# Biases added on VectorE, the last super's masked gathers left out, edge features loaded from ScalarE's queue, and one tile of K|V rows in every eight supers fetched from ScalarE's queue

**Profiler page.** How to read it: one execution, slowest core, us unless ns; L and a number is a source line. 1 busy time by engine, 2 the same in 40 slices (tenths; PEclk the granted TensorE clock), 3 DMA queues, 4 the chain that set the end, 5 groups by cost and what they waited for, 6 DMA issues and landing times.

```text
span 2106.1 us, 37800 instructions
## 1 busy us (share of the span) xinstructions
PE 1599.5 (76%) x10024; PEld 1289.2 (61%) x10024; DVE 1006.6 (48%) x2244; ACT 438.4 (21%) x1194; POOL 1573.3 (75%) x1675
## 2 busy tenths in 40 slices
PE   6997777877777777777777777778777777777775
PEld 3666666666666666566666566566666565666664
DVE  5454544444444444454455455445444444544443
ACT  3442111112112111112112121111111121111111
POOL 7767777777777777777777777777777777777775
PEclk9999877677777778777787777777777777777776
DMA  7523333333333333333333333333333333333332
GB/s 176 136 74 86 95 94 89 94 89 94 94 88 93 94 89 94 92 89 93 93 90 94 93 93 89 93 94 93 88 93 88 94 93 91 90 93 94 87 87 64
DMA packets 240690, 197.28 MB, mean 94 GB/s; under 512 B 146758, under 2 KB 212506, under 8 KB 240462
## 3 DMA queue, kind: packets, MB, share of 16 engines
q0 software_dynamic: 53248, 106.54, 19.9%
q1 hardware_dynamic: 186675, 89.62, 16.2%
q10 hardware_dynamic: 664, 0.13, 0.1%
HBM read 179.67 MB, written 16.42 MB: 93 GB/s over the span
## 4 chain that ended last, share of the span: by engine, by line
SPq 45%; DMA 18%; issue 17%; POOL 8%; PE 8%; DVE 3%; ACTq 0%; ACT 0%; POOLq 0%; DVEq 0%
DMA out<-out_win 18%; SPq L315 16%; SPq L308 9%; SPq L312 9%; POOL acc L407 7%; SPq L324 6%; SPq L298 4%; PE bank_pair L884 4%; DVE out_win L789 2%; PE bank_pair L881 2%; POOL kv L407 1%; PE wide L868 1%; SPq L323 0%; PE bank_pair L938 0%; DMA attr<-in_edge_attr 0%
## 5 line engine op out<-in xcount | busy, mean ns | idle before, releaser
L407 POOL DMA_INDIRECT acc<-kv_table,idx_slot x1200 | 1132.7, 944 | 375.8 <-issue 361.2
L407 POOL DMA_INDIRECT kv<-kv_table,idx_slot x384 | 362.3, 943 | 117.7 <-issue 114.9
L789 DVE TENSOR_TENSOR out_win<-wide,x_win 128x64 f32<-128x64 f32 x208 | 46.7, 225 | 838.7 <-DMA out<-out_win 788.2
L930 PE MATMUL wide<-ident,attr 128*128 128x128 f32 x832 | 188.6, 367 | 235.5 <-DMA attr<-in_edge_attr 233.2
L938 PE MATMUL bank_pair<-w_edge,attrT 128*128 128x128 f32 x1664 | 361.7, 385 | 0.0
L938 PEld LDWEIGHTS bank_pair<-w_edge,attrT 128*128 128x128 f32 x1664 | 310.2, 279 | 73.8 <-issue 73.8
L988 PE MATMUL wide<-msg,onehot 128*64 128x64 f32 x1664 | 157.6, 245 | 224.4 <-DVE msg L769 223.7
L973 PE MATMUL bank_pair<-q_win,onehotT 128*128 128x128 f32 x1664 | 299.0, 340 | 0.2 <-issue 0.2
L988 PEld LDWEIGHTS wide<-msg,onehot 128*64 128x64 f32 x1664 | 127.8, 153 | 265.4 <-issue 234.7
L973 PEld LDWEIGHTS bank_pair<-q_win,onehotT 128*128 128x128 f32 x1664 | 286.8, 259 | 0.4 <-issue 0.4
L930 PEld LDWEIGHTS wide<-ident,attr 128*128 128x128 f32 x832 | 120.0, 181 | 264.6 <-DMA attr<-in_edge_attr 213.1
(11 more groups left out here) (100 smaller groups left out, 1350.8 us busy)
## 6 DMA issues: line engine op xcount, KB each, us to landing
attr<-in_edge_attr SPq DMA_DIRECT2D x208, 256.0 KB
acc<-kv_table,idx_slot POOLq DMA_INDIRECT x1200
q_win<-q_table SPq DMA_DIRECT2D x416, 16.0 KB
x_win<-in_x SPq DMA_DIRECT2D x416, 16.0 KB
out<-out_win SPq DMA_DIRECT2D x416, 16.0 KB
kv<-kv_table,idx_slot POOLq DMA_INDIRECT x384
kv_table<-kvq_out SPq DMA_DIRECT2D x10, 560.0 KB
q_table<-kvq_out SPq DMA_DIRECT2D x10, 280.0 KB
```

The lines of the kernel that those rows point to most:

```text
L407: pool.indirect_dma_start(kv[k][:, t, :], None, kv_table, bass.IndirectOffsetOnAxis(idx_slot[k][:, t:t + 1], 0)).then_inc(kv_gathered[k], 16)
L930: last = nc.tensor.transpose(attrT_ps[:, g, :], attr[s].rearrange("p h g f -> p (h g f)")[:, 2 * g * F:2 * (g + 1) * F], ident[:])
```

**Timings so far.**

- median of 3 executions: 2107.15 us (2106.9 to 2107.59)
- the profiled execution's own time: 2107.94 us
- its span: 2106.1 us
- busy: TensorE, weight load: 1599.5 us (76%), 1289.2 us (61%)
- busy: VectorE, ScalarE, GpSimd: 1006.6 us (48%), 438.4 us (21%), 1573.3 us (75%)
- 60 to 115 us: TensorE, VectorE, ScalarE busy: 55.00, 23.87, 23.01 us
- 165 to 2106 us, for 208 supers: 9.33 us each

**Reference program.**

```python
h = jnp.maximum(_layernorm(x, axis=-1), 0.0)       # x: 12500 x 64, f32
Qh = (h @ WQ + bQ).reshape(n, H, D)                # H = 8, D = 8
Kh = (h @ WK + bK).reshape(n, H, D)
Vh = (h @ WV + bV).reshape(n, H, D)
Eh = (edge_attr @ WE + bE).reshape(-1, H, D)       # 212500 edges
score = Kh[src] * Qh[dst] * inv_sqrt_d * Eh
score = jnp.exp(jnp.clip(score.sum(-1, keepdims=True), -5.0, 5.0))
msg = Vh[src] * score
out = x + jax.ops.segment_sum(msg, dst, num_segments=n).reshape(n, H * D)
```

**Modification.**

- The biases of K, V and Q are added by VectorE while it evicts the projected rows; ScalarE evicted them before, and two matmuls per pair added the biases.
- The last super, which overlaps the one before it, is laid out so that its repeated edges fill whole tiles; three of its eight tiles are not gathered.
- The edge features are loaded from ScalarE's queue, two supers ahead. SyncE reads two window bases with one call and without a bounds check.
- In two slots of sixteen (11 and 4), tile 7 is not gathered by GpSimd from the second round on. ScalarE reads its 128 row numbers into registers, 16 in each of eight supers, and issues a DMA of one row for each, in three parts between its other work.

```diff
+REPEATED = OVERLAP - (G - 1) * P
+LAST_TILES = [(G - 1) * HALVES] + list(range(1, G * HALVES, HALVES))
...
+ROW_SLOTS = [11, 4]
+ROW_TILE = TILES - 1
+PARTS = UNROLL // len(ROW_SLOTS)
+ROWS = P // PARTS
+ROW_PARTS = [(0, 5), (5, 10), (10, ROWS)]
...
-            eng.dma_start(rows[FULL - lead:GP, GQ - 1, :], arr[TAIL:E].rearrange("(r e) -> r e", e=GROUP)).then_inc(loaded, 16)
+            with nc.allow_non_contiguous_dma("the repeated edges by column"):
+                eng.dma_start(rows[FULL - lead:GP - 1, GQ - 1, :].rearrange("r (p g) -> r p g", g=G),
+                              arr[TAIL:E - GROUP].rearrange("(o g p) -> o p g", o=1, g=G)).then_inc(loaded, 16)
+            eng.dma_start(rows[GP - 1:GP, GQ - 1, :], arr[E - GROUP:E].rearrange("(r e) -> r e", e=GROUP)).then_inc(loaded, 16)
...
+        def load_attr(eng, first_edge, s):
+            eng.dma_start(attr[s].rearrange("p h g f -> p h (g f)"),
+                          edge_attr[bass.ds(first_edge, SUPER), :].rearrange("(h p g) f -> p h (g f)", h=HALVES, g=G)
+                          ).then_inc(attr_loaded[s], 16)
+
+        def load_last_attr(eng, s):
+            eng.dma_start(attr[s][:, 0, :, :], edge_attr[TAIL:E - GROUP, :].rearrange("(g p) f -> p g f", p=P)).then_inc(attr_loaded[s], 16)
+            eng.dma_start(attr[s][:, 1, :, :].rearrange("p g f -> p (g f)"),
+                          edge_attr[E - GROUP:E, :].rearrange("(p g) f -> p (g f)", g=G)).then_inc(attr_loaded[s], 16)
+
+        def looped_tiles(k):
+            return [t for t in range(TILES) if k not in ROW_SLOTS or t != ROW_TILE]
...
-                return [sp.value_load(base_i[0:1, bass.ds(HALVES * sup + h, 1)], min_val=0, max_val=N - WINDOW) for h in range(HALVES)]
+                return nc.values_load_multi_w_load_instructions(
+                    base_i[0:1, bass.ds(HALVES * sup, HALVES)], engines=(mybir.EngineType.SP,), min_val=0, max_val=N - WINDOW,
+                    skip_runtime_bounds_check_because="clamped to 0 .. N - WINDOW on VectorE")[1]
...
-            def loads(sup, first_edge, k, store, first=False):
+            def loads(sup, k, store, first=False):
                 s = k % 2
                 if store:
                     done = window_bases(sup - STORE_LAG)
                     store_window(sup - STORE_LAG, s, 0, done[0], first)
                 base = window_bases(sup)
-                sp.wait_ge(attrT_done, sup - 1)
-                load_attr(first_edge, s)
...
-            def gather(sup, k, slot_used):
+            def gather(sup, k, slot_used, cols=range(TILES)):
                 pool.wait_ge(idx_staged, sup + 1 - EARLY)
                 if slot_used:
                     pool.wait_ge(msg_done, sup + 1 - UNROLL)
 
                 pool.sem_inc(gather_begun, 1)
-                for t in range(TILES):
+                for t in cols:
                     pool.indirect_dma_start(kv[k][:, t, :], None, kv_table,
                                             bass.IndirectOffsetOnAxis(idx_slot[k][:, t:t + 1], 0)).then_inc(kv_gathered[k], 16)
...
-                with pool.Fori(1, NITER) as i:
+                with pool.Fori(1, NITER - 1) as i:
                     for k in range(UNROLL):
-                        gather(UNROLL * i + k, k, True)
+                        gather(UNROLL * i + k, k, True, looped_tiles(k))
+                for k in range(UNROLL - 1):
+                    gather(NSUPER - UNROLL + k, k, True, looped_tiles(k))
+                gather(NSUPER - 1, UNROLL - 1, True, LAST_TILES)
...
-            def keep_rows(c):
-                s = c % 2
-                if c >= 2:
-                    act.wait_ge(kv_stored[s], 32 * (c // 2))
-                    act.wait_ge(q_stored[s], 32 * (c // 2))
-                for a in range(PAIRS):
-                    pair = FIRST_PAIR[c] + a
-                    act.wait_ge(rows_done, pair + 1)
-                    nc.scalar.copy(kvq_out[:, s, 2 * a:2 * a + 2, :],
-                                   node_ps[pair % NODE_BUFS][0:NP, :, 0:3 * F]).then_inc(rows_copied, 1)
...
-            for c in range(NALL + 3):
+            for c in range(NALL + 2):
                 if c < NALL:
                     square(c)
                 if 1 <= c <= NALL:
                     root(c - 1)
-                if 2 <= c <= NALL + 1:
+                if c >= 2:
                     keep_hT(c - 2)
-                if c >= 3:
-                    keep(c - 3)
             nc.scalar.activation(warm_col[:], eps_col[:], ACT.Exp).then_inc(table_warm, 1)
 
-            def turned(sup, k, slot_used):
+            for s in range(2):
+                load_attr(act, s * SUPER, s)
...
+            def turned(sup, k, slot_used, ahead=True, last=False):
                 act.wait_ge(attrT_done, sup + 1)
                 if slot_used:
                     act.wait_ge(e_done, sup - 1)
                 nc.scalar.copy(attrT[k % 2][:], attrT_ps).then_inc(attrT_copied, 1)
+                if last:
+                    load_last_attr(act, k % 2)
+                elif ahead:
+                    load_attr(act, (sup + 2) * SUPER, k % 2)
...
+            def load_row_idx(sup, n):
+                act.dma_start(row_idx[n][:], src[bass.ds(sup * SUPER + GROUP, GROUP)].rearrange("(o e) -> o e", o=1)).then_inc(row_idx_loaded[n], 16)
+
+            def row_numbers(i, k, first, final):
+                n, part = k // PARTS, k % PARTS
+                if n == 0 and not first:
+                    sup, loads = UNROLL * i + ROW_SLOTS[0], i
+                elif n == 1 and not final:
+                    sup, loads = UNROLL * (i + 1) + ROW_SLOTS[1], i + 1
+                else:
+                    return []
+                if part == 0:
+                    act.wait_ge(row_idx_loaded[n], 16 * loads)
+                    act.sem_inc(fetch_begun, 1)
+                    act.wait_ge(msg_done, sup - UNROLL + 1)
+                    act.sem_inc(fetch_begun, 1)
+                numbers = row_idx[n][:, part * ROWS * G:(part + 1) * ROWS * G].rearrange("o (p g) -> o p g", g=G)[:, :, G - 1]
+                return nc.values_load_multi_w_load_instructions(
+                    numbers, engines=(mybir.EngineType.Activation,), min_val=0, max_val=N - 1,
+                    skip_runtime_bounds_check_because="src holds row numbers of x")[1]
+
+            def fetch_rows(k, nodes, part_of):
+                n, row = k // PARTS, k % PARTS * ROWS
+                for r in range(*part_of) if nodes else []:
+                    act.dma_start(kv[ROW_SLOTS[n]][row + r:row + r + 1, ROW_TILE, :], kv_table[bass.ds(nodes[r], 1), :]
+                                  ).then_inc(rows_fetched[n], 16)
+
+            def load_next_row_idx(i, k):
+                if k == 0:
+                    load_row_idx(UNROLL * (i + 1) + ROW_SLOTS[1], 1)
+                if k == PARTS:
+                    load_row_idx(UNROLL * (i + 1) + ROW_SLOTS[0], 0)
...
+                with act.Fori(1, NITER - 1) as i:
                     for k in range(UNROLL):
                         turned(UNROLL * i + k, k, True)
+                        load_next_row_idx(i, k)
+                        nodes = row_numbers(i, k, False, False)
+                        fetch_rows(k, nodes, ROW_PARTS[0])
                         weights(UNROLL * i + k - 1, False)
+                        fetch_rows(k, nodes, ROW_PARTS[1])
                         carry_on(UNROLL * i + k - 1)
+                        fetch_rows(k, nodes, ROW_PARTS[2])
...
+            def keep_rows(c):
+                s = c % 2
+                if c >= 2:
+                    dve.wait_ge(kv_stored[s], 32 * (c // 2))
+                    dve.wait_ge(q_stored[s], 32 * (c // 2))
+                for a in range(PAIRS):
+                    pair = FIRST_PAIR[c] + a
+                    dve.wait_ge(rows_done, pair + 1)
+                    nc.vector.tensor_tensor(kvq_out[:, s, 2 * a:2 * a + 2, :], node_ps[pair % NODE_BUFS][0:NP, :, 0:3 * F],
+                                            b_kvq[0:NP, None, :].to_broadcast([NP, 2, 3 * F]), ALU.add).then_inc(rows_copied, 1)
+
+            def keep_edges(j):
+                if j in SLOT_AT and 2 * RW <= SLOT_AT[j] < 4 * RW:
+                    dve.wait_ge(idx_turned, GQ if SLOT_AT[j] < 3 * RW else 2 * GQ)
+                for a in range(EPAIRS):
+                    pair = FIRST_PAIR[NCHUNK + j] + a
+                    dve.wait_ge(rows_done, pair + 1)
+                    nc.vector.tensor_tensor(kv[j][:, 2 * a:2 * a + 2, :], node_ps[pair % NODE_BUFS][:, :, 0:2 * F],
+                                            b_kvq[:, None, 0:2 * F].to_broadcast([P, 2, 2 * F]), ALU.add).then_inc(rows_copied, 1)
...
-                nc.vector.memset(dst_rel[0:OVERLAP // G, FULL, :], -1.0).then_inc(masked, 1)
+                nc.vector.memset(dst_rel[:, FULL, 0:G - 1], -1.0).then_inc(masked, 1)
+                nc.vector.memset(dst_rel[0:REPEATED, FULL, G - 1:G], -1.0).then_inc(masked, 1)
...
+                if c >= 3:
```

(97 more changed lines are left out.)

46 lines of the change are left out of this document (20 added, 26 removed).

**Effect.** Slower: a run takes 38.6% more time than it did.

The changed kernel takes 2920.47 us (median of 4, 2917.33 to 2922.74), the kernel before 2107.37 us beside it: a ratio of 1.3856, 95% interval 1.3834 to 1.3878. The change costs 813 us. The profiled execution's span is 2915.5 us.

What follows compares the result with a forecast made beforehand. The prediction took GpSimd's gathers to bound the loop: 2107 us less 33.7 us for removed gathers and 6 us for the node stage gives 2067 us. Likeliest was 2068 us, range 2050 to 2190 us.

Steps and rivals of the forecast that it cites:

- it fits, narrowly: ScalarE's queue in the loop: fetches, features and register load need 8.5 us of a super's 9.84 us on GpSimd.
- Size of a fetch: ScalarE's queue: a one-row fetch with its address worked out in registers takes 0.40 us, 6.4 us for 16 per super.
- Size of the register load: ScalarE's queue: loading 16 registers with row numbers takes one to two us per super.
- The strongest way to the other side: In ScalarE's queue, a fetch costs 0.5 us or more: 10.7 us a super, about 2215 us; slower by over 0.2%: 0.39.
- the node stage shortens and gives 6 us: Node stage: 44.3 us of TensorE bias matmuls go, VectorE takes the evictions, and GpSimd can use 6 us.
- 27 gathers of 1.249 us leave the path, 33.7 us: GpSimd's loop: 24 gathers from two slots and 3 masked ones are removed, saving 33.7 us on the bounding path.

**Why the prediction was wrong.**

The main cause of the measured outcome: ScalarE's queue lies in the cycle from one super to the next, and what the change puts there, a register load of 3.58 us and sixteen fetches of 0.39 us, makes that cycle 13.4 us (13.56 on average) where GpSimd needs 9.84 (126 gathers of 1.249 us in 16 supers). The changed kernel without the fetches and their loads took 2130.7 us instead of 2920.5; with one fetch in sixteen and the loads kept it took 2099.5. With all fetches but no loads it took 2100.8; that edit also made each fetch cheaper, 0.325 us for 0.39, which by an estimate from its trace hides about 60 us of loss at most, of 790. So it takes both.

- **Step: "it fits, narrowly". This one failed.** The prediction added the work of ScalarE's queue to 8.5 us and held it against GpSimd's 9.84 us a super, as if the queue could work through. It can't: after each exponential it has to see VectorE's messages and TensorE's sums before the second carry, 4.18 us in one super of the trace, and only 1.8 us of them were filled with fetches. The rest of the round has to follow in order: 2.4 us of fetches, 1.4 us of copies and the feature load, 3.05 us of register load beyond the copy, 2.2 us of fetches. That sums to 13.3 us with the start of the exponential. The same fetches in another order (2, 11 and 3 in the three places instead of 5, 5 and 6) took 2746.7 us, so the place counts and not only the amount.
- **What each part of the error is worth.** With the load at its measured 3.58 us instead of 1.5 the prediction's own sum is 10.6 us, already over 9.84, but in 192 supers that makes about 145 us and not 813. Of the 4.9 us between 8.5 and 13.4 about 2.1 are the load and 2.4 the part of the wait that nothing filled.
- **Size of a fetch: right.** 0.40 us was estimated and 0.39 measured, 0.235 for issuing the DMA and the rest for the address and the gaps between.
- **Size of the register load: wrong.** One to two us were taken for sixteen registers, with no row behind them, and it is 3.58 us. The trace of the kernel before had a price to start from: one value took 0.268 us there. Two take 0.473 and sixteen 3.576 in the kernel after, so about 0.2 us for each further one. The Trainium skill, page "Runtime: NRT & Kernel Launch", section "Instruction fetch mechanics", gives about 200 ns per register even in bulk. The traces agree, at 0.205 to 0.22 us for each further register, here loaded from on-chip memory.
- **The strongest way to the other side: right in kind, far too small.** It had ScalarE late and every engine waiting, at 10.7 us a super and 2215 us, which lies outside the stated range (2190 at most). Its sum also leaves out the 16 of 208 supers that fetch nothing, some 150 us at the 9.33 us of the kernel before. The trace shows 13.56 us a super with fetches. The load is 2.1 us longer than its 1.5, and the unfilled wait is 2.4 us where it had 0.6 for all waits; its fetches, at 0.5 us, were 1.8 us too dear.
- **TensorE's clock adds to it, but doesn't decide.** The prediction had no word on it. From 400 to 1000 us the granted clock is 0.60, for 0.76 before: TensorE waits more, is granted the lower level more of the time, and its sums, which ScalarE waits for, take 2.97 instead of about 1.8 us. That this share follows from the waiting is read from the traces; no run held the clock up by itself. In the kernel without the register loads (its fetches at 0.325 us) a super at the lower level from end to end lasted 9.25 us, under GpSimd's 9.84, so the lower clock doesn't make the loss without the load.
- **Step: the node stage shortens and gives 6 us. Wrong in sign.** VectorE's busy share (23.87 of 55 us) left room for the evictions, but its program order did not: it waits for each projected pair before it takes up the next chunk. With the biases moved to VectorE alone the kernel took 2133.2 us, 25.3 us more, and the gather into the first slot that the loop frees started 25.3 us later.
- **Step: 27 gathers of 1.249 us leave the path, 33.7 us. Right, where GpSimd bounds.** Without any fetch, the changed kernel took 2130.7 us with the 24 gathers on GpSimd and 2101.1 us (a single run) without them, a difference of 29.6 for 30.0. So even with fetches that cost nothing the whole change would end near 2101 us, 0.3% faster, and not at 2067. The masked three gathers had no run of their own.

The Trainium skill, page "DMA: Bandwidth & Descriptors", section "Issuing engines are not separate DMA queues", says that initiating DMAs on several engines only saves sequencer time, "usually small relative to the DMA itself". For DMAs of one row of 512 bytes, this case shows the sequencer's time to be what decides: 16 x 0.39 us and the load of 3.58 us are 9.8 us of the queue's time in a super of 13.4. How long such a DMA itself takes no view here shows.

**What to carry to other kernels.**

Before you move DMA issues to an engine that looks idle, walk once round its program and add up its waits for other engines as well as its work: a queue that hands results on in each iteration has as room only the gaps in which the *queue* waits, and the idle time that a profile prints for the compute engine also counts time in which the queue was issuing. Then ask of each gap what waits behind it. The same holds for an eviction moved to an engine with a low busy share: in program order it blocks whatever comes after it.

**What was not expected of the hardware.**

- A register load is about 0.27 us for one value and 0.2 to 0.22 us for each further one, in one instruction: 0.268, 0.473 and 3.576 us for 1, 2 and 16.
- A small DMA issued behind others takes 0.235 us of the queue's time (median of 3072), and one by itself after other work 0.476 us (median of 192, the kernel with one fetch in sixteen). With the instruction that makes its address, a fetch takes 0.39 us of the queue; with the address worked out ahead of the loop it took about 0.325.
- 3072 DMAs of one row among the gathers left GpSimd's gather at 0.944 us, and the kernel with them but without the loads took as long as the one without either (2100.8 and 2101.1 us).
